# Tower kernel: GpSimd's plane copies moved ahead of both powers, and planes ahead of z on the SP queue

## The chip, the cores and the metric

One core of one Trainium2 chip. The metric is the device time of the program in microseconds (us); lower is better. Three runs of the kernel before gave 215.62, 215.81 and 216.56, median 215.81.

## The reference, cut to what matters

x is (8, 750, 80) in float32. Three stages, with B = 8 batches and T = 746 rows of C = 128 channels each:

```python
h = tok(x)                                   # 5-tap context product, relu, batch norm over all rows
h = h + attn(layernorm(h))                   # softmax(z z^T) z, per batch, 746 x 746
h = h + ffn(layernorm(h))                    # Haar split of h, gelu MLP on its low band, Haar merge
```

The batch norm needs all batches before the first row of h exists. From there on each batch is on its own: its first layer norm gives z, the scores z z^T and their exponentials give e, e times z (with a column of ones for the denominator) gives the attention, added to h it is h2; the second layer norm gives n.

## The kernel before, in words

Everything stays in SBUF. A batch's 746 rows are taken as even and odd rows (par 0 and 1), each in 3 tiles of up to 128 rows: NT = 6 tiles of 128x128 a batch. The engines run lists written out by hand, tied by semaphores.

**Context stage** (0 to about 48 us): products (L441), relu, statistics; y holds all batches with channels on the partitions.

**Attention stage** (about 52 to 186 us). TensorE, for batch b: six `scores` (L556 to L558), which need the transposed z of b (`zt_in`), then six `attend` (L573). ScalarE: six exponentials (L780), `split_hi` of z(b+1) (L786), `second_norm` of b-1 (n, L795), `copy_ll`, and `normalise_halves` (h_pl, L766). VectorE, for batch b (L1057 to L1070), in this order: `add_attention(b-1)` (L965 reciprocal; L971 three times a half: PSUM times rden plus h; L976, six statistics of h2), `second_moments(b-1)` (six small instructions, L996 to L1007), `first_stats(b+1)` (L988, L984 for batches 1 and 2), `first_moments(b+1)`, `second_offsets(b-1)` (L1019), `first_norm(b+1)` (z, L1044, six tiles, then z_split, L1049, twice), `band(b-1)` (L1025 to L1033, needs n), `residual(b-1)` (r, L1053, raises `r_ok`, which starts at 1, to b+1). VectorE's and TensorE's batches 2 to 5 are a loop of the hardware; 0, 1, 6 and 7 are written out.

The powers that both layer norms need (variance to the power -1/2) are GpSimd's: L376 for the second norm, L380 for the first.

**h by rows.** h comes out of the batch norm by channels and is needed by rows. For batches 1 and 2 TensorE transposes it. For batches k + 2, k = 1 to 5, it goes another way: ScalarE writes h_pl (L766), GpSimd's `split_h(k)` copies its 32-bit words into two planes of 16-bit halves (L362, two copies), the SP queue transposes each plane by DMA (L299), and GpSimd's `merge_h(k)` puts the halves together into r (L369, two copies). `first_stats(k+2)` waits for that (`h_merged`).

**GpSimd's list** (L373 to L385): for each b the power of `second_moments(b-1)`, the power of `first_moments(b+1)`, `split_h(b+1)`, `merge_h(b)`.

**SP's list** in this stage (L287 to L299): for each b the two transposes of z_split(b) into zt (L290), then the two of the planes of k = b (L299), which wait for `split_h(b)` and for `merge_h(b-1)`.

**MLP and stores** (about 186 us on): `hidden`, `gelu`, `project`, `finish`, stores.

z is read from SBUF (r) for batches 3 to 7 and from PSUM (h_ps) for batches 1 and 2:

```python
nc.vector.tensor_scalar(z[u][:, i, 0:C], h_ps[:, i, :] if isinstance(b, int) and b < 3 else h(b, i),
                        ln_mean[:, NT + i:NT + i + 1], ln_rstd[:, NT + i:NT + i + 1], ALU.subtract, ALU.mult)
```

Of the kernel before, what the change touches and what calls it, by code (L numbers as in the profile page):

```python
# [13 lines left out]
B, L, D = 8, 750, 80  # L14
# [37 lines left out]
def tower_kernel(nc, x, tok_w, tok_b, tok_gamma, tok_beta, fc1_w, fc1_b, fc2_w, fc2_b, consts, out):  # L52
    ctx = ExitStack()
    with ctx:
# [52 lines left out]
        h_halves = sb("h_halves", [C, 2, NT * P], U16)  # L107
        ht_halves = sb("ht_halves", [P, 2, NT, C], U16)
# [111 lines left out]
        h_pl_ok, h_halves_ok = sem("h_pl_ok"), sem("h_halves_ok")  # L220
        ht_in, h_merged = sem("ht_in"), sem("h_merged")
# [28 lines left out]
        @block.sync  # L250
        def _(sp):
            def load_x(b, u):
                sp.dma_start(xin[u][:, 0:NB - 1, 0:PF], x_v[b, 0:FULL, :].rearrange("(j p) n -> p j n", p=P))\
                  .then_inc(x_in[u], 16)
                sp.dma_start(xin[u][0:XROWS[-1], NB - 1, 0:PF], x_v[b, FULL:NPX, :]).then_inc(x_in[u], 16)

                for s in range(1, SPAN):
                    sp.dma_start(xin[u][:, 0:NB - 1, P + s * PB:P + (s + 1) * PB],
                                 x_v[b, s:s + FULL, P:PF].rearrange("(j p) n -> p j n", p=P)).then_inc(x_in[u], 16)
                at = x_v[b, FULL + 1:FULL + 2, P:PF].offset  # L260
                sp.dma_start(xin[u][0:ROWS[-1], NB - 1, PF:XW].rearrange("p (s n) -> p s n", n=PB),
                             bass.AP(tensor=x.tensor, offset=at, ap=[[PF, ROWS[-1]], [PF, SPAN - 1], [1, PB]]))\
                  .then_inc(x_in[u], 16)

            load_x(0, 0)
            load_x(1, 1)
            sp.dma_start(bias_c[:, :], tok_b.rearrange("(p a) -> p a", a=1)).then_inc(bias_in, 16)
            sp.wait_ge(x_tr, 1)
            load_x(2, 0)
            sp.dma_start(interp2, consts[:, 0:P]).then_inc(cst_in, 16)  # L270
            sp.dma_start(half2, consts[:, P:2 * P]).then_inc(half_in, 16)
            sp.dma_start(fc1_rows[:, :, :], fc1_w.rearrange("(k p) c -> p k c", p=P)).then_inc(fc_in, 16)
            sp.dma_start(fc2_rows[:, :], fc2_w).then_inc(fc_in, 16)
            sp.wait_ge(x_tr, 2)
            load_x(3, 1)
            for col, src in ((gamma_c, tok_gamma), (beta_c, tok_beta)):
                sp.dma_start(col[:, :], src.rearrange("(p a) -> p a", a=1)).then_inc(col_in, 16)
            for k in range(KC):
                sp.dma_start(fc1_bias[:, k:k + 1], fc1_b[P * k:P * k + P].rearrange("(p a) -> p a", a=1))\
                  .then_inc(col_in, 16)  # L280
            sp.dma_start(fc2_bias[0:CH, :], fc2_b.rearrange("(p a) -> p a", a=1)).then_inc(col_in, 16)
            with sp.Fori(2, B // 2) as i:
                for u in range(2):
                    sp.wait_ge(x_tr, 2 * i + u - 1)
                    load_x(2 * i + u, u)

            for b in range(1, B):  # L287
                for par in range(2):
                    sp.wait_ge(z_split_ok, 2 * b - 1 + par)
                    sp.dma_start_transpose(zt[:, par, :, :].rearrange("c h (j p) -> c (h j) p", p=P),  # L290
                                           z_split[:, par, :, :, :].rearrange("p h j c -> p (h j c)"))\
                      .then_inc(zt_in, 16)
                k = b
                if k <= B - 3:
                    for half in range(2):
                        sp.wait_ge(h_halves_ok, 2 * k - 1 + half)
                        if k > 1:
                            sp.wait_ge(h_merged, k - 1)
                        sp.dma_start_transpose(ht_halves[:, half, :, :], h_halves[:, half, :]).then_inc(ht_in, 16)  # L299

            def store_blocks(b):
                sp.dma_start(out_v[b, 0:FULL, :].rearrange("(j p) n -> p j n", p=P),
                             r[:, b, 0:NB - 1, :, :].rearrange("p j t c -> p j (t c)")).then_inc(out_done, 16)

            def store_rest(b):
                sp.dma_start(out_v[b, FULL:NP, :],
                             r[0:ROWS[-1], b, NB - 1, :, :].rearrange("p t c -> p (t c)")).then_inc(out_done, 16)

            with sp.Fori(0, B - 1) as b:
                sp.wait_ge(o_ok, b + 1)  # L310
                store_blocks(b)
                store_rest(b)
            sp.wait_ge(out_done, 32 * (B - 1))
            sp.wait_ge(stored_last, 32)


        @block.gpsimd
        def _(pool):
            pool.memset(shift_c[:, :], SHIFT).then_inc(cleared, 1)
            pool.memset(minus_half[:, :], -0.5)  # L320
            pool.memset(wpad[:, 0:D], 0.0)
            pool.memset(wpad[:, D + TAPS * D:], 0.0).then_inc(cleared, 1)
            for u in range(2):
                pool.memset(xa_hi[u][:, NPX:NPX + 1].bitcast(FP32), 0.0)
                pool.memset(xa_lo[u][:, NPX:NPX + 1].bitcast(FP32), 0.0)
                pool.memset(xb_hi[u][:, NP:NPE].bitcast(FP32), 0.0)
                pool.memset(xb_lo[u][:, NP:NPE].bitcast(FP32), 0.0)
            pool.memset(y[:, B * T:], 0.0)
            pool.memset(zt[:, :, :, NPE:], 0.0)
            pool.memset(e[:, :, T:], 1.0)  # L330
            pool.memset(u_sb[0][:, NPE:], 0.0)
            pool.memset(u_sb[1][:, NPE:], 0.0).then_inc(r_ok, 1)
            for u in range(2):
                pool.memset(z[u][:, :, C:C + 1], 1.0).then_inc(cleared, 1)


            pool.wait_ge(half_in, 16)
            pool.tensor_tensor(spread, half2, half2, ALU.add).then_inc(spread_ok, 1)

            pool.wait_ge(bn_step, 2)  # L340
            pool.tensor_tensor(bn_rstd[:, :], bn_var[:, :], minus_half[:, 0:1], ALU.pow).then_inc(bn_rstd_ok, 1)


            for par in (1, 0):
                lo, hi = NT + NB * par, NT + NB * par + NB
                pool.wait_ge(ln0_step, 5 if par == 1 else 11)
                pool.tensor_tensor(ln_rstd[:, lo:hi], ln_var[:, lo:hi], minus_half[:, 0:NB], ALU.pow)\
                    .then_inc(rstd0_ok, 1)

            pool.wait_ge(folded_ok, 1)  # L350
            pool.wait_ge(zt_lo_ok, 1)
            pool.tensor_tensor(fc1_lo[:, :], fc1_raw, fc1_hi[:, :].bitcast(FP32), ALU.subtract)\
                .then_inc(fold_ok, 1)

            def split_h(k):

                pool.wait_ge(h_pl_ok, k)
                if k > 1:
                    pool.wait_ge(ht_in, 32 * (k - 1))
                pairs = h_pl[:, :, :].rearrange("c a n -> c (a n)").bitcast(U16).rearrange("c (n two) -> c n two", two=2)  # L360
                for half in range(2):
                    pool.tensor_copy(h_halves[:, half, :], pairs[:, :, half]).then_inc(h_halves_ok, 1)  # L362

            def merge_h(k):

                pool.wait_ge(ht_in, 32 * k)
                pairs = h_all(k + 2).bitcast(U16).rearrange("p t j (c two) -> p t j c two", two=2)
                for half in range(2):
                    last = pool.tensor_copy(pairs[:, :, :, :, half],  # L369
                                            ht_halves[:, half, :, :].rearrange("p (t j) c -> p t j c", t=2))  # L370
                last.then_inc(h_merged, 1)

            for b in range(B + 1):  # L373
                if b > 0:
                    pool.wait_ge(ln2_step, LN_STEPS * (b - 1) + 5)
                    pool.tensor_tensor(ln_rstd[:, 0:NT], ln_var[:, 0:NT], minus_half[:, 0:NT], ALU.pow)\  # L376
                        .then_inc(rstd2_ok, 1)
                if b < B - 1:
                    pool.wait_ge(ln1_step, LN_STEPS * b + 5)
                    pool.tensor_tensor(ln_rstd[:, NT:], ln_var[:, NT:], minus_half[:, 0:NT], ALU.pow)\  # L380
                        .then_inc(rstd1_ok, 1)
                if b + 3 < B:
                    split_h(b + 1)
                if 0 < b and b + 2 < B:
                    merge_h(b)  # L385


        @block.tensor
# [865 lines left out]
```

## Time and profile before

| | |
|---|---|
| median of 3 runs | 215.81 us |
| the profiled execution | 216.07 us, of which the span (first to last instruction) 214.3 us |
| granted TensorE clock | 0.999 of full speed |
| busy: TensorE | 194.8 us, 91% |
| busy: VectorE | 138.9 us, 65% |
| busy: ScalarE | 121.3 us, 57% |
| busy: GpSimd | 42.8 us, 20% |

Times within the profile count from the span's start. In its rows PE is TensorE, PEld its weight loads, DVE VectorE, ACT ScalarE, POOL GpSimd, SPq the queue of SyncE; "us" behind the start is how long an instruction, or an unbroken run of xN alike, lasted. What stands in brackets is the idle time of the engine before it and what ended it. A wait is put down to the semaphore that came last.

### The profile page before, as it was taken

How to read it: one execution, taken by the hardware profiler on the slowest of the kernel's cores; microseconds unless marked ns; L12 is line 12 of the kernel's file. 1: busy time of each engine (PE TensorE's matmuls, PEld its weight loads, DVE VectorE, ACT ScalarE, POOL GpSimd, SP SyncE). 2: the span in 40 equal slices, each digit the busy share in tenths (PEclk: the TensorE clock that was granted, in tenths of full speed). 3: DMA queues.
4: the chain of work that ended last, by engine and by line, in shares of the span. 5: the costliest groups of instructions: out<-in, count | busy, mean ns of one | idle time of the engine just before them, and what ended most of it. 6: DMA issues, size and time to landing. Idle time of an engine off the chain costs nothing.

```text
span 214.3 us, 4053 instructions
## 1 busy us (share of the span) xinstructions
PE 194.8 (91%) x1354; PEld 159.6 (74%) x1354; DVE 138.9 (65%) x462; ACT 121.3 (57%) x216; POOL 42.8 (20%) x63
## 2 busy tenths in 40 slices
PE   7999999989899999995997699499699999999992
PEld 3899999965479689694596489279479689866561
DVE  1454434458265777876976969697695836279894
ACT  2453344336766767918736753582585598369630
POOL 2000000013222371280073056026022020020000
PEclk9999999999999999999999999999999999999999
DMA  5553530000003305103301500700301200004246
GB/s 146 117 137 66 121 67 0 0 2 0 2 3 73 73 3 111 39 3 74 73 3 37 110 2 0 147 0 0 73 2 26 51 2 3 0 0 143 87 135 211
DMA packets 34216, 11.46 MB, mean 53 GB/s; under 512 B 27128, under 2 KB 34136, under 8 KB 34200
## 3 DMA queue, kind: packets, MB, share of 16 engines
q1 hardware_dynamic: 33510, 10.61, 22.0%
q10 hardware_dynamic: 690, 0.65, 0.9%
q8 instruction: 8, 0.13, 0.3%
q14 instruction: 8, 0.07, 0.1%
HBM read 3.48 MB, written 3.06 MB: 31 GB/s over the span
## 4 chain that ended last, share of the span: by engine, by line
PE 48%; DVE 30%; issue 7%; ACT 7%; POOL 4%; DMA 1%; DVEq 1%; SPq 0%; ACTq 0%
PE bank L441 16%; DVE z L1044 8%; PE bank L573 8%; ACT n L795 5%; PE bank L605 4%; POOL ln_rstd L380 4%; DVE h L971 3%; DVE ln L976 3%; PE bank L394 2%; PE bank L556 2%; PE bank L557 2%; DVE ln L988 2%; PE bank L558 2%; PE bank L592 2%; PE bank L593 2%
## 5 line engine op out<-in xcount | busy, mean ns | idle before, releaser
L573 PE MATMUL bank<-z,e 128*128 128x129 f32 (+1 forms) x576 | 68.1, 276 | 0.0
L573 PEld LDWEIGHTS bank<-z,e 128*128 128x128 f32 (+1 forms) x576 | 66.7, 190 | 0.9
L780 ACT ACTIVATE e<-bank,shift_c 128x746 f32<-128x746 f32 x48 | 42.5, 885 | 16.6 <-PE bank L558 14.4
L556 PE MATMUL bank<-zt 128*128 128x373 f16 x94 | 30.3, 323 | 11.8 <-DMA zt<-z_split 11.8
L557 PE MATMUL bank<-zt 128*128 128x373 f16 x96 | 30.9, 322 | 0.1
L558 PE MATMUL bank<-zt 128*128 128x373 f16 x96 | 30.9, 322 | 0.0
L376 POOL TENSOR_TENSOR ln_rstd<-ln_var,minus_half 128x6 f32<-128x6 f32 x8 | 10.6, 1322 | 79.7 <-DVE ln_mean L1007 79.7
L556 PEld LDWEIGHTS bank<-zt 128*128 128x128 f16 x94 | 9.2, 98 | 18.7 <-DMA zt<-z_split 12.7
L786 ACT ACTIVATE z_split<-z 128x384 f16<-128x384 f32 x14 | 7.3, 525 | 27.2 <-DVE z L1044 27.2
L832 ACT ACTIVATE g<-bank,fc_bias 128x374 f32<-128x374 f32 x32 | 15.7, 575 | 10.8 <-PE bank L593 10.8
L730 ACT ACTIVATE y<-bank,bias_c 128x373 f32 (+1 forms) x16 | 9.2, 574 | 20.0 <-PE bank L441 20.0
L1044 DVE TENSOR_SCALAR z<-r,ln_mean,ln_rstd 128x128 f32 (+1 forms) x30 | 16.4, 630 | 6.0 <-POOL ln_rstd L380 6.0
L908 DVE BATCH_NORM_STATS2 bn<-y (+1 forms) x16 | 8.8, 548 | 17.1 <-ACT y L730 17.1
L795 ACT ACTIVATE n<-h,ln_off,ln_rstd 128x128 f32<-128x128 f32 x48 | 19.3, 484 | 0.0
L971 DVE SCALAR_TENSOR_TENSOR h<-bank,rden,r 128x128 f32<-128x128 f32 x48 | 13.9, 345 | 1.5 <-DVE rden L965 0.6
L558 PEld LDWEIGHTS bank<-zt 128*128 128x128 f16 x96 | 9.4, 98 | 5.8
L557 PEld LDWEIGHTS bank<-zt 128*128 128x128 f16 x96 | 9.4, 98 | 5.4 <-DVE zt L1136 0.5
L1025 DVE TENSOR_TENSOR q<-n 128x384 f32<-128x384 f32 x8 | 4.5, 557 | 12.2 <-ACT n L795 12.2
L605 PE MATMUL bank<-g,fc_t 128*64 128x374 f32 x64 | 12.0, 491 | 0.0
L441 PE MATMUL bank<-xa_hi,w_hi 128*128 128x374 f32 x48 | 11.5, 348 | 0.5 <-ACT w_hi L712 0.5
L380 POOL TENSOR_TENSOR ln_rstd<-ln_var,minus_half 128x6 f32<-128x6 f32 x7 | 9.2, 1319 | 11.0 <-DVE ln_mean L1007 11.0
L592 PE MATMUL bank<-ll_t,fc_hi 128*128 128x374 f32 x32 | 11.3, 355 | 0.0
(144 smaller groups left out, 313.9 us busy)
## 6 DMA issues: line engine op xcount, KB each, us to landing
out<-r SPq DMA_DIRECT2D x7, 256.0 KB
xin<-in_x SPq DMA_DIRECT2D x8, 160.0 KB
out<-r SPq DMA_DIRECT2D x7, 117.0 KB
xin<-in_x SPq DMA_DIRECT2D x8, 74.4 KB
xin<-in_x SPq DMA_DIRECT2D x16, 32.0 KB
fc_rows<-in_L_ffn_fc_w SPq DMA_DIRECT2D x1, 256.0 KB, 3.0
out<-r ACTq DMA_DIRECT2D x1, 256.0 KB
xin<-in_x SPq DMA_DIRECT2D x8, 29.2 KB
```

The costliest lines, as they stand in the source:

```text
L380: pool.tensor_tensor(ln_rstd[:, NT:], ln_var[:, NT:], minus_half[:, 0:NT], ALU.pow)\
L441: last = nc.tensor.matmul(y_ps[:, par, 0:NPE], lhs, rhs, start=(k == 0), stop=(k == 3 * (SPAN + 1) - 1))
L556: nc.tensor.matmul(dst, w_hi_z, zt[:, par, 0, 0:NP], start=True, stop=False)
L557: nc.tensor.matmul(dst, w_hi_z, zt[:, par, 1, 0:NP], start=False, stop=False)
L558: last = nc.tensor.matmul(dst, w_lo_z, zt[:, par, 0, 0:NP], start=False, stop=True)
L573: last = nc.tensor.matmul(o_ps[:, par, j * (C + 1):(j + 1) * (C + 1)], e[0:rows, k, tile_cols(i):tile_cols(i) + P], z[zu][0:rows, k, :], s ...
L605: last = nc.tensor.matmul(u_ps[rows, u, 0:NPE], fc2_t[:, k, :], g[u][:, k, :], start=(k < 2), stop=(k >= KC - 2))
L780: nc.scalar.activation(e[:, i, 0:T].rearrange("p (a n) -> p a n", a=2), s_bufs[i % 3 if b >= 2 else i % 2], ACT.Exp, bias=shift_c[:, :]).t ...
L795: last = nc.scalar.activation(n[:, i, :], h2[:, i, :], ACT.Identity, bias=ln_off[:, i:i + 1], scale=ln_rstd[:, i:i + 1])
L832: nc.scalar.activation(g[u][:, k, :], f_ps[:, k, 0:NPE], ACT.Gelu, bias=fc1_bias[:, k:k + 1]).then_inc(g_ok, 1)
L971: last = nc.vector.scalar_tensor_tensor(h2[:, i, :], ov[:, j, 0:C], rden[:, i:i + 1], h(b, i), ALU.mult, ALU.add)
L1044: last = nc.vector.tensor_scalar(z[u][:, i, 0:C], h_ps[:, i, :] if isinstance(b, int) and b < 3 else h(b, i), ln_mean[:, NT + i:NT + i + 1 ...
```

## The change

In GpSimd's loop the split of the next planes and the merge of these move from the end of an iteration to its start, ahead of both powers, behind a new wait for `r_ok` >= b. The first split stays behind the first power (b = 0). On SP the planes' transposes of batch b go ahead of z's for b = 2 to 5; for b = 1 they stay behind.

```diff
--- before.py
+++ after.py
@@ SP queue @@
-            for b in range(1, B):
+            def transpose_z(b):
                 for par in range(2):
                     sp.wait_ge(z_split_ok, 2 * b - 1 + par)
                     sp.dma_start_transpose(zt[:, par, :, :].rearrange("c h (j p) -> c (h j) p", p=P),
                                            z_split[:, par, :, :, :].rearrange("p h j c -> p (h j c)"))\
                       .then_inc(zt_in, 16)
-                k = b
-                if k <= B - 3:
-                    for half in range(2):
-                        sp.wait_ge(h_halves_ok, 2 * k - 1 + half)
-                        if k > 1:
-                            sp.wait_ge(h_merged, k - 1)
-                        sp.dma_start_transpose(ht_halves[:, half, :, :], h_halves[:, half, :]).then_inc(ht_in, 16)
+
+            def transpose_halves(k):
+                for half in range(2):
+                    sp.wait_ge(h_halves_ok, 2 * k - 1 + half)
+                    if k > 1:
+                        sp.wait_ge(h_merged, k - 1)
+                    sp.dma_start_transpose(ht_halves[:, half, :, :], h_halves[:, half, :]).then_inc(ht_in, 16)
+
+            transpose_z(1)
+            transpose_halves(1)
+            for b in range(2, B):
+                if b <= B - 3:
+                    transpose_halves(b)
+                transpose_z(b)
@@ GpSimd @@
             for b in range(B + 1):
+                if 0 < b and b + 2 < B:
+                    pool.wait_ge(r_ok, b)
+                    if b + 3 < B:
+                        split_h(b + 1)
+                    merge_h(b)
                 if b > 0:
                     pool.wait_ge(ln2_step, LN_STEPS * (b - 1) + 5)
                     pool.tensor_tensor(ln_rstd[:, 0:NT], ln_var[:, 0:NT], minus_half[:, 0:NT], ALU.pow)\
@@
                     pool.wait_ge(ln1_step, LN_STEPS * b + 5)
                     pool.tensor_tensor(ln_rstd[:, NT:], ln_var[:, NT:], minus_half[:, 0:NT], ALU.pow)\
                         .then_inc(rstd1_ok, 1)
-                if b + 3 < B:
-                    split_h(b + 1)
-                if 0 < b and b + 2 < B:
-                    merge_h(b)
+                if b == 0:
+                    split_h(1)
```

## Rows read from the trace of the kernel before

**Rows 1.** The page: chain of waits that ended last, by engine

```profile
PE 48%; DVE 30%; issue 7%; ACT 7%; POOL 4%; DMA 1%; DVEq 1%; SPq 0%; ACTq 0%
```

**Rows 2.** List of waits (total, times, longest us), and TensorE's timeline, scores' first matmuls

```profile
PE bank L556 <- DMA zt<-z_split: 11.8, 5, 3.2
...
84.75 0.32 PE L556 MATMUL bank<-zt 128*128 128x373 f16 x1
...
102.03 0.33 PE L556 MATMUL bank<-zt 128*128 128x373 f16 x1 [2.91 <-DMA zt<-z_split]
...
168.39 0.33 PE L556 MATMUL bank<-zt 128*128 128x373 f16 x1 [0.45 <-DMA zt<-z_split]
```

**Rows 3.** VectorE's timeline, one round of its loop: start us, us

```profile
101.98 0.95 DVE L1053 TENSOR_TENSOR r<-h,n 128x768 f32 x1
...
105.19 1.26 DVE L976 BATCH_NORM_STATS2 ln<-h 128x6 f32<-128x128 f32 x6
106.48 0.17 DVE L996 TENSOR_TENSOR ln_dif<-ln 128x6 f32<-128x6 f32 x1
...
110.98 3.96 DVE L1044 TENSOR_SCALAR z<-r,ln_mean,ln_rstd 128x128 f32 x6 [1.21 <-POOL ln_rstd L380]
...
119.51 0.95 DVE L1053 TENSOR_TENSOR r<-h,n 128x768 f32 x1
```

**Rows 4.** VectorE's timeline, z and residual of other rounds

```profile
84.23 0.95 DVE L1053 TENSOR_TENSOR r<-h,n 128x768 f32<-128x768 f32 x1
...
93.47 3.95 DVE L1044 TENSOR_SCALAR z<-r,ln_mean,ln_rstd 128x128 f32 x6 [1.21 <-POOL ln_rstd L380]
...
146.02 2.93 DVE L1044 TENSOR_SCALAR z<-r,ln_mean,ln_rstd 128x128 f32 x6 [1.21 <-POOL ln_rstd L380]
...
153.52 0.95 DVE L1053 TENSOR_TENSOR r<-h,n 128x768 f32 x1
...
162.16 1.63 DVE L1044 TENSOR_SCALAR z<-r,ln_mean,ln_rstd 128x128 f32<-128x128 f32 x6 [1.21 <-POOL ln_rstd L380]
...
168.35 0.95 DVE L1053 TENSOR_TENSOR r<-h,n 128x768 f32<-128x768 f32 x1
```

**Rows 5.** GpSimd's timeline, batch 1 and one iteration of the loop

```profile
73.46 1.33 POOL L376 TENSOR_TENSOR ln_rstd<-ln_var,minus_half 128x6 f32<-128x6 f32 x1 [3.51 <-DVE ln_mean L1007]
76.23 1.32 POOL L380 TENSOR_TENSOR ln_rstd<-ln_var,minus_half 128x6 f32<-128x6 f32 x1 [1.45 <-DVE ln_mean L1007]
...
107.29 1.32 POOL L376 TENSOR_TENSOR ln_rstd<-ln_var,minus_half 128x6 f32<-128x6 f32 x1 [10.41 <-DVE ln_mean L1007]
...
110.83 1.59 POOL L362 COPY h_halves<-h_pl 128x768 uint16<-128x768 uint16 x2
112.36 2.03 POOL L369 COPY r<-ht_halves 128x768 uint16<-128x768 uint16 x2
```

**Rows 6.** Timelines of SP's queue and ScalarE; time of a plane's transpose from issue to landing

```profile
69.21 2.54 SPq L299 DMA_TRANSPOSE ht_halves<-h_halves  x2
80.47 2.54 SPq L290 DMA_TRANSPOSE zt<-z_split  x2
...
100.57 1.30 ACT L766 ACTIVATE h_pl<-y,bn_shift,bn_scale 128x384 f32<-128x384 f32 x2
...
DMA to landing us min/median/max: 2.8/2.8/2.9
```

**Rows 7.** Lines of VectorE (duration ns min/median/max, first and last start), and timelines near 11 us

```profile
L1044 DVE TENSOR_SCALAR z<-bank,ln_mean,ln_rstd x12: 406/410/416, 62.9 to 79.2; 128x128 f32<-128x128 f32 x12
...
L1049 DVE TENSOR_TENSOR z_split<-z,z_split x14: 544/557/1346, 64.8 to 164.4; 128x384 f16<-128x384 f32 x14
...
L899 DVE TENSOR_TENSOR xa_lo<-bank,xa_hi x8: 548/549/550, 6.9 to 38.2; 128x375 fp32r<-128x375 f32 x8
...
11.12 0.40 POOL L338 TENSOR_TENSOR spread<-half 128x128 f32<-128x128 f32 x1 [9.30 <-DMA half<-in_consts]
...
11.33 0.55 DVE L899 TENSOR_TENSOR xa_lo<-bank,xa_hi 128x375 fp32r<-128x375 f32 x1 [1.49 <-ACT xb_hi L725]
```

## The prediction

> **What bounds the kernel now.** I read the chain of waits first. TensorE has 48% of it and VectorE 30% [rows 1], so neither engine bounds the whole run; the stage has to be looked at. The list of waits says where TensorE stops in the attention part: five times, 11.8 us in all, it waits for the transposed z of the next batch [rows 2]. Batch 2's scores start at 84.75 with no wait, batch 7's after only 0.45. So batches 3 to 6 hold some 11.3 us of idle TensorE, and z sets their pace.
>
> VectorE's timeline then shows what makes z late. I measure a round of VectorE from the end of one `residual` (L1053) to the end of the next. The round from 102.93 (101.98 + 0.95) to 120.46 lasts 17.53 [rows 3]. It has three parts: 8.05 to the start of z, 3.96 for the six z instructions, 5.52 from their end to the end of `residual` (z_split, ScalarE's n, band). In the last round before the end, 154.47 to 169.30, the same six instructions take 1.63 and the round 14.83 [rows 4]. What differs is GpSimd: at 110.83, right behind the first power, it starts two copies of L362 (1.59), then two of L369 (2.03), until 114.39 [rows 5], and z runs from 110.98 to 114.94. In the round with L369's two copies alone z takes 2.93; with none, 1.63 [rows 4]. So four copies cost z 2.33 (3.96 less 1.63), two cost 1.30.
>
> **Part 1, z without the copies beside it.** The copies of iterations 2, 3, 4 and 5 of GpSimd's loop leave z. z falls from 3.95, 3.96, 3.96 and 2.93 to 1.63 each [rows 3, 4]: 2.32 + 2.33 + 2.33 + 1.30 = 8.28 us off VectorE's rounds. (Batch 2's z reads PSUM and is no part of it.) Nothing absorbs it: the part behind z is 5.52 with a slow z and 5.52 or 5.51 with a fast one [rows 3, 4], so it moves with z's end. TensorE needs about 14.35 a batch: from 84.75 to 99.1, where its wait of 2.91 for batch 3 begins [rows 2]. The other parts of a round are 8.29 + 5.52 in the first round of the loop, 8.05 + 5.52 in the three behind it (I read the first of them) and 7.69 + 5.51 in the last, which isn't in the loop [rows 3, 4]. With z at 1.63 the rounds are 15.44, three of 15.20, and 14.83. All are above 14.35; VectorE stays the bound and TensorE takes nothing of the 8.28 away.
>
> **Part 2, where the copies go.** Iteration b now waits for `r_ok` >= b, the end of `residual(b-2)`. Behind that wait on GpSimd stand split, merge, the second-norm power and the first-norm power; `second_offsets` and `first_norm` on VectorE wait for the powers. Four copies take 3.56 (110.83 to 114.39). The power L376 starts at 107.29 now, 4.36 after `residual`'s end at 102.93. A semaphore from VectorE reaches GpSimd in about 0.1, and there are two more waits, so I put the copies at 0.1 to 3.7 behind `residual`: the power has 0.65 to spare and costs nothing. If each L369 copy grew by 0.3, the cover would be used up.
>
> Inputs of the copies: h_pl for split(4) is ready at 101.87 [rows 6] against `residual`'s end at 102.93; both follow ScalarE's n, so the 1.06 between them stays. Stats of batch b+2 need merge(b) only a round later. Nothing there.
>
> **Part 3, what the copies now stand beside.** They cover L965 twice (PSUM), L971 six times (PSUM, with h from SBUF) and L976 six times (one SBUF input), and then reach L996. No row of before has L971 or L976 beside a copy; the bounds are these. Below, 0: z from PSUM takes 406 to 416 ns [rows 7] with a copy beside it or none (batch 2's six stand beside the copies that follow the power of 76.23 [rows 5], batch 1's beside nothing), and the L899 that starts at 11.33, beside a GpSimd operation on SBUF that lasts from 11.12 to 11.52, has the 548 to 550 ns of all its kind although it reads PSUM and SBUF as L971 does [rows 7]. Nothing is removed from these instructions, so there is no gain. Above, the price that z paid, 2.33 a round. I take 0, since L899 has L971's kinds of operand; L976 has no such witness. L1049, two inputs from SBUF, does get held: 1346 at the most where 557 is the median [rows 7]. L996 is of that kind, and it starts 3.55 after `residual`'s end (106.48) [rows 3] against copies until 3.7. Between 0 and a whole copy (1.06) I take 0.15, in three rounds: +0.45. In the fourth, merge alone ends at 2.1 and meets none.
>
> The Trainium skill ("SBUF — State Buffer", section on SBUF's two separate sides) says that GpSimd and VectorE lock one shared pair of ports for a whole instruction, and that VectorE needs it in a 2-port mode or with two SBUF inputs. By that rule L971 and L976 are free and the sum stays as it is. The Trainium skill ("Perfetto Trace Analysis", section on optimizing Scalar/DVE operations) warns that work shared out between those two engines may not help, as they share a read port; taken for every VectorE instruction that is my second rival.
>
> **Part 4, iteration 1 pays.** `r_ok` >= 1 holds from the start, so split(2), merge(1) go ahead of both powers in batch 1. They wait for the transposes of split(1): issued on SP from 69.21 to 71.75, the second at about 70.5, landing 2.8 later: 73.3 to 73.4 [rows 6]. Copies until 73.4 + 3.56 = 76.96. The powers wait behind them: L376 to 76.96 instead of 73.46, L380 to 76.96 + 1.3 = 78.2 instead of 76.23 [rows 5]. Some small two-input instructions of VectorE (75.4 to 76.2) interleave with the last copies; they are done before 78.2, but may stretch a copy. I take 2.1, between 1.97 and 2.5. The whole round behind it waits (z(2), n(0), residual(0)): +2.1. TensorE's spare time at 84.75 is about 0.2, and it would be late with or without that.
>
> **Part 5, SP.** Planes(k) (two issues, 2.54) now stand ahead of z(k), and wait for split(k) and merge(k-1). For k = 2: copies done 77.0, issues until 79.5; z(2) comes at 80.47 now [rows 6] and at about 82.3 then (1.97 later, less what z_split gains). For k = 3 and on: copies done 3.7 after `residual`, issues until 6.3, landed by 7.8; z's first transpose comes at 8.05 plus more than 2. Nothing; were merge later by 3 us, SP would hold z back.
>
> **Sum.** +2.1 - 8.28 + 0.45 = -5.73 us, at batch 7's scores (168.39 to 162.7) and unchanged to the end, as nothing behind it is touched. Profiled execution: 216.07 us about a span of 214.3 (1.8 outside). The three runs have a median of 215.81, 0.26 below it. So 210.3 against the former, **210.1** against the latter.
>
> **Rivals.**
> 1. Only L976 is held by the merge copies. Merge runs from 1.6 to 3.7 behind `residual`, L976 from 2.26 to 3.52 (105.19 and 106.45 less 102.93 [rows 3]). The first waits till about 2.65, the second till 3.7, four more follow at 0.21 (1.26 / 6): it ends at 4.75, 1.2 late, three times: +3.6 - 0.45 = 3.15. Time 213.2. For it: L976 reads SBUF, like the slowed z. Against it: L899 reads a tensor from SBUF too and wasn't held. 10%.
> 2. **Slower:** every VectorE instruction that reads SBUF is held, L971 and L976 alike. Place: the first 3.7 us behind `residual` in four rounds. Price: z's, 2.32 + 2.33 + 2.33 + 1.30 = 8.28, which takes back part 1 whole (L996 is then late anyway), and 2.1 of part 4 stays: 217.9. It decides from a hold of (8.28 - 2.1) / 4 = 1.5 us a round. For it: the copies slowed both z and L1049. Against it: L899. 9%.
> 3. Part 4 is smaller or larger. If nothing of it reached the end (a slack in batch 1 that I don't see), 208.0; if VectorE's moments were starved and z came 4 late, 212.0. 9%.
> 4. The wait on `r_ok` has no effect because planes or h_pl come late, so that copies fall on z again, and the powers stand behind them: +3.5 a round, far slower. Margins of 1.06 and 7 us speak against it. 2%.
>
> The forecast itself has 70%, 209.3 to 211.2 (part 4 by 1.9 to 2.6, L996 by 0 to 0.3 a round, the runs' own scatter of 0.5).
>
> **How the numbers follow.** Half a per cent, 1.1 us, is about what a measurement of this kernel tells from no change. Faster (under 214.7): forecast, rivals 1 and 3, less a little for a mixture of 1 and 2: 0.85. Within it: 0.06, a partial hold of L971. Slower: rival 2 less the mixtures, and rival 4: 0.09. The range leaves out rival 2, rival 4 and the far end of rival 3: 208.8 to 213.8.
>
> **What would show it.** Each step has a row afterwards:
> - z of batches 3 to 6 at 1.63 (part 1). If it is over 2.5, copies still stand beside it.
> - Copies from 0.1 to 3.7 behind each `residual`, L376 4.36 to 4.5 behind it (part 2).
> - L971 as long as before, L976's six at 1.26 (part 3). 1.5 us more in a round is rival 2; 1.2 in L976 alone is rival 1.
> - L380 of batch 1 at 78.2 to 78.7 (part 4), and batch 2's scores at about 86.4 (82.3, the second issue 1.3 later, 2.8 to land) in place of 84.75.
> - TensorE's waits for z: about 0.8 us each in batches 3 to 6, and about 1.5 at batch 2.
> - SP issues planes(k) before z(k) is ready (part 5).
> The prediction is wrong if z stays slow, if the loop's rounds are over 15.7, or if time appears behind 162.7 that wasn't behind 168.39.

## The result, and the profile after

The changed kernel takes **209.22 us** (209.15, 209.21, 209.23, 210.19) against 215.81: ratio 0.970, 95% interval 0.966 to 0.974. The profiled execution has a span of 207.4 against 214.3. The prediction said 210.1, between 208.8 and 213.8; its own band for the forecast, 209.3 to 211.2, was just missed, by 0.1.

In the rows of the changed kernel GpSimd's lines are 7 to 12 higher than before (split L369, merge L376, the powers L388 and L392), VectorE's and TensorE's 10 higher (z L1054, residual L1063, statistics of h2 L986, first of the small instructions L1006).

VectorE's timeline of the changed kernel, z and `residual` of the rounds that [rows 3, 4] show for before:

```profile
79.18 2.00 DVE L1054 TENSOR_SCALAR z<-bank,ln_mean,ln_rstd 128x128 f32<-128x128 f32 x6 [1.12 <-POOL ln_rstd L392]
...
85.73 0.95 DVE L1063 TENSOR_TENSOR r<-h,n 128x768 f32<-128x768 f32 x1
...
94.97 1.63 DVE L1054 TENSOR_SCALAR z<-r,ln_mean,ln_rstd 128x128 f32 x6 [1.21 <-POOL ln_rstd L392]
...
101.15 0.95 DVE L1063 TENSOR_TENSOR r<-h,n 128x768 f32 x1
...
102.36 0.87 DVE L981 SCALAR_TENSOR_TENSOR h<-bank,rden,r 128x128 f32<-128x128 f32 x3 [0.16 <-DVE rden L975]
...
104.36 1.26 DVE L986 BATCH_NORM_STATS2 ln<-h 128x6 f32<-128x128 f32 x6
105.65 0.17 DVE L1006 TENSOR_TENSOR ln_dif<-ln 128x6 f32<-128x6 f32 x1
...
116.34 0.95 DVE L1063 TENSOR_TENSOR r<-h,n 128x768 f32 x1
...
140.50 1.63 DVE L1054 TENSOR_SCALAR z<-r,ln_mean,ln_rstd 128x128 f32 x6 [1.21 <-POOL ln_rstd L392]
...
161.49 0.95 DVE L1063 TENSOR_TENSOR r<-h,n 128x768 f32<-128x768 f32 x1
```

z takes 1.63 in every batch from 3 on, where [rows 3, 4] have 3.95, 3.96 and 2.93. From the end of `residual(0)` (86.68) to that of `residual(5)` (162.44) VectorE needs 75.76; before it was 84.12 (85.18 to 169.30). That is 8.36 less, and z alone makes 8.28. Behind `residual` nothing is longer with the copies beside it: three L981 (L971 of before) take 0.87, six L986 (L976) their 1.26 [rows 3], and L1006 starts 3.55 behind the end of `residual` (102.10) as before. L971 in the kernel before, with no copy beside it:

```profile
103.19 0.87 DVE L971 SCALAR_TENSOR_TENSOR h<-bank,rden,r 128x128 f32<-128x128 f32 x3 [0.16 <-DVE rden L965]
```

GpSimd's timeline of the changed kernel, to be held against [rows 5] (residual's end is at 102.10):

```profile
61.04 1.32 POOL L392 TENSOR_TENSOR ln_rstd<-ln_var,minus_half 128x6 f32<-128x6 f32 x1 [4.71 <-DVE ln_mean L1017]
...
72.98 1.60 POOL L369 COPY h_halves<-h_pl 128x768 uint16<-128x768 uint16 x2 [3.50 <-DMA ht_halves<-h_halves]
74.52 2.00 POOL L376 COPY r<-ht_halves 128x768 uint16<-128x768 uint16 x2
76.46 1.32 POOL L388 TENSOR_TENSOR ln_rstd<-ln_var,minus_half 128x6 f32<-128x6 f32 x1
77.76 1.31 POOL L392 TENSOR_TENSOR ln_rstd<-ln_var,minus_half 128x6 f32<-128x6 f32 x1
...
102.17 1.59 POOL L369 COPY h_halves<-h_pl 128x768 uint16<-128x768 uint16 x2 [7.30 <-DVE r L1063]
103.70 2.01 POOL L376 COPY r<-ht_halves 128x768 uint16<-128x768 uint16 x2
106.47 1.32 POOL L388 TENSOR_TENSOR ln_rstd<-ln_var,minus_half 128x6 f32<-128x6 f32 x1 [0.76 <-DVE ln_mean L1017]
```

and the power of batch 0 in the kernel before:

```profile
61.50 1.32 POOL L380 TENSOR_TENSOR ln_rstd<-ln_var,minus_half 128x6 f32<-128x6 f32 x1 [4.71 <-DVE ln_mean L1007]
```

Two things are to be read. In batch 1 the powers stand behind the copies with no idle time between, and from the first L392 (61.04) to the next (77.76) it is 16.72, where the kernel before has 14.73 (61.50 to [rows 5]'s 76.23): **1.99 is paid**. In the loop the copies run from 0.07 to 3.61 behind `residual`, and GpSimd then idles 0.76 before its power.

TensorE's waits for z, the changed kernel (list of waits):

```profile
PE bank L566 <- DMA zt<-z_split: 5.3, 6, 1.4
```

It was 11.8 [rows 2]; of the 5.3, batch 2 has 1.36, which is new, and the batches behind it 0.8 to 1.1 each.

The balance in the profiles: rounds -8.36, batch 1 +1.99, and the stage ahead of attention ended 0.46 earlier in this execution (61.04 against 61.50), with the rounding -6.9 in the span. The 0.46 does not come from the change, which touches nothing ahead of 61: the same point lies between 60.9 and 61.9 in the profiles of the experiments. In a later comparison on another chip the changed kernel had 210.05 against 216.09, which is 6.0 less.

### The profile page after: what moved, and what is told of

It reads as the page before. It is cut to its first block, busy times and chain, and to the rows that moved or that the text cites. A ratio compares the mean times of both kernels' runs of the same rounds, so it can differ in the third digit from the quotient of the medians.

```text
span 207.4 us, 4054 instructions
## 1 busy us (share of the span) xinstructions
PE 194.5 (94%) x1354; PEld 159.2 (77%) x1354; DVE 130.7 (63%) x462; ACT 120.8 (58%) x216; POOL 42.5 (20%) x63
## 4 chain that ended last, share of the span: by engine, by line
PE 42%; DVE 29%; ACT 9%; POOL 8%; issue 7%; DMA 3%; DVEq 1%; SPq 0%; POOLq 0%; ACTq 0%
PE bank L451 16%; DVE z L1054 6%; ACT n L805 6%; POOL ln_rstd L392 4%; PE bank L615 4%; PE bank L583 4%; DVE h L981 3%; DVE ln L986 3%; DVE ln L998 2%; PE bank L602 2%; PE bank L404 2%; PE bank L603 2%; DVE r L1063 2%; PE bank L567 2%; POOL h_halves L369 2%
## 5 line engine op out<-in xcount | busy, mean ns | idle before, releaser
L388 POOL TENSOR_TENSOR ln_rstd<-ln_var,minus_half 128x6 f32<-128x6 f32 x8 | 10.6, 1322 | 42.0 <-DVE ln_mean L1017 42.0
L981 DVE SCALAR_TENSOR_TENSOR h<-bank,rden,r 128x128 f32<-128x128 f32 x48 | 13.9, 345 | 1.5 <-DVE rden L975 0.6
L369 POOL COPY h_halves<-h_pl 128x768 uint16<-128x768 uint16 x10 | 8.0, 825 | 31.3 <-DVE r L1063 22.3
L1054 DVE TENSOR_SCALAR z<-r,ln_mean,ln_rstd 128x128 f32 (+1 forms) x30 | 8.2, 343 | 6.0 <-POOL ln_rstd L392 6.0
L376 POOL COPY r<-ht_halves 128x768 uint16<-128x768 uint16 x10 | 10.0, 1047 | 7.3 <-DVE r L1063 7.3
```

What stands on the lines that cost most here:

```text
L981: last = nc.vector.scalar_tensor_tensor(h2[:, i, :], ov[:, j, 0:C], rden[:, i:i + 1], h(b, i), ALU.mult, ALU.add)
L1054: last = nc.vector.tensor_scalar(z[u][:, i, 0:C], h_ps[:, i, :] if isinstance(b, int) and b < 3 else h(b, i), ln_mean[:, NT + i:NT + i + 1 ...
```

## The experiments

The theory: z's instructions read and write SBUF and are held by GpSimd's copies; L971 and L976 are not; so the copies are free behind `residual`, and cost only where they stand ahead of the first-norm power (batch 1) or beside instructions with two inputs from SBUF. (L976 too reads one tensor from SBUF and writes to SBUF; what sets z apart from it, the theory does not say.) Rivals: the gain is SP's order; the wait on `r_ok` does nothing; the copies cost something spread out in their new place; batch 1 pays nothing.

**1. GpSimd's order alone.** The diffs of runs 1 to 3 are written with the two functions of the changed kernel; `transpose_z` and `transpose_halves` hold what stood in the loop before.

```diff
(changed kernel, SP)
-            transpose_z(1)
-            transpose_halves(1)
-            for b in range(2, B):
-                if b <= B - 3:
-                    transpose_halves(b)
-                transpose_z(b)
+            for b in range(1, B):
+                transpose_z(b)
+                if b <= B - 3:
+                    transpose_halves(b)
```

> GpSimd's list as changed, SP's as before (z(k) ahead of planes(k)). My theory: the planes of k then land about 1.5 us behind the end of residual(k-2) (z's issue + 2.54 + 1.27 + 2.8), so the copies of iterations 2 to 4 start 1.5 late, reach over the six small two-input instructions of the second moments, and hold them; the second-norm power starts 0.8 late. About 1 us a round, three rounds: 212.2 us (211.2 to 213.2), with z still at 1.63. Rival, that the order on SP doesn't matter because GpSimd's new order alone makes the gain: 209.2.

Measured: 214.72 us, ratio 0.994 (0.992 to 0.996). The mechanism was the one expected and its price was sized 2.5 us too low. VectorE's timeline of this kernel behind `residual` (L999 is the first of the small instructions, L1004 the third):

```profile
103.09 0.95 DVE L1056 TENSOR_TENSOR r<-h,n 128x768 f32 x1
...
106.29 1.26 DVE L979 BATCH_NORM_STATS2 ln<-h 128x6 f32<-128x128 f32 x6
107.58 0.95 DVE L999 TENSOR_TENSOR ln_dif<-ln 128x6 f32<-128x6 f32 x1
108.46 0.16 DVE L1001 TENSOR_TENSOR ln_sum<-ln 128x12 f32<-128x12 f32 x1
108.65 0.85 DVE L1004 SCALAR_TENSOR_TENSOR ln_sq<-ln_dif 128x6 f32<-128x6 f32 x1
```

and GpSimd's beside it:

```profile
105.99 1.59 POOL L362 COPY h_halves<-h_pl 128x768 uint16<-128x768 uint16 x2 [9.18 <-DMA ht_halves<-h_halves]
107.52 2.01 POOL L369 COPY r<-ht_halves 128x768 uint16<-128x768 uint16 x2
```

The copies start 1.95 behind `residual` (104.04), where the changed kernel has 0.07, as they wait for the planes to land, so that merge stands beside the second moments. An instruction on six elements a partition that takes 0.17 alone lasts 0.95, and another 0.85: two of them, one for each merge copy, cost 1.46, and the round from 104.04 to 120.69 is 16.65 instead of 15.19. I had reckoned with 1, and expected 212.2 (211.2 to 213.2). So the order on SP is not an extra: without it GpSimd's order keeps only 1.3 us (216.06 to 214.72) of the 6.6.

**2. SP's order alone.**

```diff
(kernel before, SP)
-            for b in range(1, B):
-                transpose_z(b)
-                if b <= B - 3:
-                    transpose_halves(b)
+            transpose_z(1)
+            transpose_halves(1)
+            for b in range(2, B):
+                if b <= B - 3:
+                    transpose_halves(b)
+                transpose_z(b)
```

> SP's list as changed, GpSimd's as before. My theory: z stays at 3.96 beside the copies, and z's transposes now wait for planes(k), which wait for merge(k-1): 1.5 us later in batches 3 to 5 and some 3.4 in batch 2. TensorE's scores start that much later, but VectorE's round of 17.5 is longer than TensorE's 14.35 by more than that, so it is hidden: 215.8 us (215.5 to 216.5). Rival, that part of the gain of the change is SP's order by itself: under 215.

Measured: 217.96 us, ratio 1.007 (1.004 to 1.010); its ten executions spread from 215.53 (mean granted clock 0.989) to 218.12 (0.976). The mean clock alone does not set the time, as the kernel before has executions of 216.4 and 216.5 at 0.976. The expectation missed by 2. The rival, that SP's order makes gain, falls too. The profile is of an execution of 217.80. Busy time by stretch (the stretch and its length; PE, PEld, DVE, ACT, POOL busy, each with its count; then the granted clock, the DMA share and GB/s):

```profile
86.00:88.00 2.00, 0.00 (x0) 0.00 (x0) 1.87 (x9) 0.00 (x0) 0.00 (x0) 0.63 0.74 142
88.00:90.00 2.00, 1.63 (x6) 0.82 (x7) 1.59 (x11) 0.00 (x0) 0.90 (x1) 0.50 0.00 0
90.00:92.00 2.00, 2.00 (x8) 0.96 (x7) 1.69 (x11) 0.88 (x1) 0.81 (x2) 0.50 0.01 4
92.00:94.00 2.00, 2.00 (x10) 1.02 (x9) 0.96 (x2) 1.03 (x2) 2.00 (x3) 0.67 0.00 0
94.00:96.00 2.00, 2.00 (x14) 1.25 (x13) 2.00 (x3) 1.87 (x3) 2.00 (x3) 1.00 0.00 0
```

TensorE waited 3.88 us for batch 2's z, and behind that its granted clock was 0.50, the lower of its two levels (1.2 GHz against 2.4), until some 93. Batch 2 then ended at 105.0 instead of 99.1, and VectorE was held up twice behind it:

```profile
98.03 1.03 DVE L1056 TENSOR_TENSOR z_split<-z,z_split 128x384 f16<-128x384 f32 x2 [1.03 <-ACT z_split L793]
...
105.20 0.18 DVE L972 RECIPROCAL rden<-bank 128x3 f32<-128x3 f32 x1 [0.73 <-PE bank L580]
```

First ScalarE is late with its part of z_split, as it still had the exponentials of batch 2 to do (until 97.59); then `attend` itself is late. The rounds to 103.35 and 121.68 have 18.60 and 18.33 where before had 17.75 and 17.53. My reckoning that 3.4 late is hidden by rounds of 17.5 left the clock out. An estimate of what it did: in the kernel before the exponentials of a batch end 6.78 behind the start of its scores (84.75 to 91.53), which from 88.37 gives 95.15, ahead of z's first half; here they took 9.22.

**3. SP's order in batches 3 to 5 alone**, to separate batch 2's wait from the order as such.

```diff
(run 2, SP)
+            transpose_z(2)
+            transpose_halves(2)
-            for b in range(2, B):
+            for b in range(3, B):
```

> The kernel before with SP's new order for batches 3 to 5 alone; in batch 2 planes stay behind z. My theory of the run with the whole new order: its loss came from batch 2, where TensorE waited 3.88 us, the granted clock fell to 0.50 for some 6 us behind it, and attend(2) ended late enough for VectorE to wait for it; the 1.5 us by which z's transposes are late in batches 3 to 5 are hidden, as VectorE's rounds are 17.5. Then this kernel takes the time of before: 215.9 us (215.5 to 216.4), ratio 1.000 (0.998 to 1.002). Rival, that every batch with planes ahead of z costs: over 216.8.

Measured: 216.29 us, ratio 1.002 (1.000 to 1.004). Nearly the time of before; the median is not over 216.8, though three of its ten executions are, at 217.0 to 217.3. In the profile (an execution of 215.51) TensorE waits 4.60 for batch 3's z and 3.12 for batch 5's, and the granted clock falls to 0.50 behind both:

```profile
104.00:106.00 2.00, 2.00 (x8) 1.02 (x7) 1.93 (x11) 0.86 (x1) 0.00 (x0) 0.50 0.00 0
...
138.00:140.00 2.00, 1.88 (x7) 0.92 (x8) 1.82 (x9) 0.00 (x0) 0.00 (x0) 0.50 0.00 0
```

VectorE's rounds are 17.75, 17.50, 17.50 and 16.48 all the same, as before (17.75, 17.53, 17.52, 16.49). So nearly all of run 2's 1.9 was batch 2's, where TensorE has no time to spare (no wait at 84.75 in [rows 2]); planes ahead of z, and the lower clock behind them, cost little in the batches behind it while VectorE's rounds are long.

**4. Without the wait on r_ok.**

```diff
(changed kernel, GpSimd)
-                    pool.wait_ge(r_ok, b)
```

> The changed kernel without the wait on r_ok. My theory: the copies of iterations 3 and 4 start when h_pl is ready, 1.1 us earlier, beside the residual L1063, which has two inputs from SBUF and is held until a copy ends, about 0.75 each; those of iteration 2 start in the residual and lose at most 0.3; those of iteration 5 need no h_pl and fall on z again, 1.3. Sum +2.8: 212.0 us (211 to 212.6). Rival, that the wait is no more than an order that the data force anyway: 209.2. A third: that earlier copies leave more room ahead of the powers: under 209.

Measured: 212.26 us, ratio 0.981 (0.978 to 0.984), as the theory has it. VectorE's timeline of this kernel: two rounds with a longer `residual`, then z of batch 5 beside a merge; and GpSimd's copies beside the first `residual`:

```profile
101.90 1.58 DVE L1062 TENSOR_TENSOR r<-h,n 128x768 f32 x1
...
117.71 1.58 DVE L1062 TENSOR_TENSOR r<-h,n 128x768 f32 x1
...
127.33 2.93 DVE L1053 TENSOR_SCALAR z<-r,ln_mean,ln_rstd 128x128 f32 x6 [1.21 <-POOL ln_rstd L391]
...
101.84 2.32 POOL L369 COPY h_halves<-h_pl 128x768 uint16<-128x768 uint16 x2 [6.22 <-ACT h_pl L775]
```

`residual`, two inputs from SBUF, takes 0.63 more twice, and z the 1.30 of [rows 4]'s 2.93: 2.56 together, and the rounds are 2.54 longer than the changed kernel's. The hold works both ways: the two split copies last 2.32 here and not 1.59, and where `residual` (86.48 to 87.43) starts ahead of them (86.75), it keeps its 0.95 and they take 2.13. The wait orders nothing that the data need; it keeps the copies off `residual` and z.

**5. merge(1) behind the powers.** Split(2) stays ahead; a second buffer lets planes(2) go out before merge(1).

```diff
(changed kernel)
+        ht_halves = [sb(f"ht_halves{v}", [P, 2, NT, C], U16) for v in range(2)]
...
-                    if k > 1:
-                        sp.wait_ge(h_merged, k - 1)
-                    sp.dma_start_transpose(ht_halves[:, half, :, :], h_halves[:, half, :]).then_inc(ht_in, 16)
+                    if k > 2:
+                        sp.wait_ge(h_merged, k - 2)
+                    sp.dma_start_transpose(ht_halves[k % 2][:, half, :, :], h_halves[:, half, :]).then_inc(ht_in, 16)
...
-                    merge_h(b)
+                    if b > 1:
+                        merge_h(b)
...
+                if b == 1:
+                    merge_h(1)
```

> The changed kernel with merge(1) behind both powers of iteration 1 (split(2) stays ahead of them) and two buffers for the transposed planes, so that planes(2) need not wait for merge(1). My theory: the first-norm power of batch 1 goes back by about 1.9 us (start 76.3 instead of 78.2, in the time of the kernel before) and the whole run with it: 207.3 us (207.0 to 207.7). merge(1) then stands beside z from PSUM, which isn't held. Rival, that what iteration 1 pays is hidden in batch 1: 209.2.

Measured: 207.77 us, ratio 0.960 (0.958 to 0.963). Run again beside the changed kernel on one chip:

> The changed kernel as it is, beside the next one on the same chip. Both theories of iteration 1 expect the ratio of 0.970 again (0.967 to 0.973).

> The version with merge(1) behind the powers and two buffers again, beside the changed kernel on the same chip, to set the difference between them clear of the chip's. If what iteration 1 pays is the wait of the first-norm power, 1.3 to 2.0 us less than the changed kernel (ratio 0.960 to 0.964); if the earlier difference was the chip's, none.

Measured: 210.05 for the changed kernel, ratio 0.971 (0.969 to 0.973); 208.19 for this version, ratio 0.963 (0.961 to 0.965): 1.86 less. GpSimd's timeline of the first of these runs:

```profile
61.64 1.32 POOL L393 TENSOR_TENSOR ln_rstd<-ln_var,minus_half 128x6 f32<-128x6 f32 x1 [4.71 <-DVE ln_mean L1020]
...
76.45 1.32 POOL L393 TENSOR_TENSOR ln_rstd<-ln_var,minus_half 128x6 f32<-128x6 f32 x1
77.73 2.00 POOL L376 COPY r<-ht_halves 128x768 uint16<-128x768 uint16 x2
```

14.81 from power to power, against 16.72 in the changed kernel and 14.73 before: 1.91 back, and 1.86 in the time. Batch 1's delay was on the path, whole.

**6. Two buffers and nothing else.** The diff is that of run 5 without its last two changes.

> The changed kernel with two buffers for the transposed planes and nothing else. My theory: planes(2) then go out before merge(1), but z(2) did not wait for them, so nothing changes: 209.3 us (209.0 to 209.6), ratio 0.970. Rival, that the gain of merge(1) behind the powers came from the buffers and not from the place of merge(1): 207.5, ratio 0.960.

Measured: 209.90 us, ratio 0.971 (0.968 to 0.974), that of the changed kernel. The buffers alone give nothing; it is merge(1)'s place.

**7. Split behind the powers, merge ahead.**

```diff
(changed kernel, GpSimd; SP issues planes(k) behind z(k) for k over 2)
-                    if b + 3 < B:
-                        split_h(b + 1)
+                    if b == 1:
+                        split_h(2)
...
+                if 1 < b and b + 3 < B:
+                    split_h(b + 1)
```

> The changed kernel, but split(3) to split(5) stay behind both powers as in the kernel before; merge keeps its place ahead of them, and SP issues planes(k) behind z(k) for k over 2. My theory: z stands beside two split copies and takes 1.63 + 1.03 = 2.66 in batches 3 to 5 (the 2.33 of four copies less the 1.30 of two merges); merge starts at 1.65 behind the residual and touches the second moments, 0.17 a round in four rounds (as in the fourth round of the run with SP's old order). Sum +3.8 on the changed kernel: 213.0 us (212.3 to 213.8). Rival, that the merges alone made z slow (they write and read more): 209.9.

Measured: 212.84 us, ratio 0.987 (0.984 to 0.989). VectorE's timeline of this kernel, z in one round:

```profile
111.29 2.54 DVE L1057 TENSOR_SCALAR z<-r,ln_mean,ln_rstd 128x128 f32 x6 [1.21 <-POOL ln_rstd L393]
```

and GpSimd's beside it:

```profile
111.14 1.59 POOL L370 COPY h_halves<-h_pl 128x768 uint16<-128x768 uint16 x2
```

z has 2.54 (2.66 was expected): 0.91 for two split copies, where two merge copies cost 1.30 [rows 4]. So both kinds of copy hold z, split by 0.46 a copy and merge by 0.65, 2.21 of the 2.33 of all four.

**8. Copies of two elements.** This kernel leaves out nearly all of the planes' copying: h of batches 3 to 7 is zero. Lists, waits and transposes stay.

```diff
(changed kernel, GpSimd)
-                    pool.tensor_copy(h_halves[:, half, :], pairs[:, :, half])
+                    pool.tensor_copy(h_halves[:, half, 0:2], pairs[:, 0:2, half])
...
-                    last = pool.tensor_copy(pairs[:, :, :, :, half], ...)
+                    last = pool.tensor_copy(pairs[:, 0, 0, 0:2, half], ht_halves[:, half, 0, 0:2])
```

> The changed kernel with all lists and waits as they are, but each plane copy of GpSimd cut to two elements, and r (batches 3 to 7) and the planes set to zero at the start; so h of batches 3 to 7 is left out. My theory: all that the changed kernel still pays for the copies is iteration 1's wait, about 2.0: 207.3 us (206.9 to 207.7), rounds of 15.4 and 15.2 as in the changed kernel. Rival, that the copies cost more in their new place (port or memory, spread over L971 and L976, too little to see in one row): under 206.5, rounds under 15.0.

Measured: 207.59 us, ratio 0.961 (0.958 to 0.964). `residual` in this kernel:

```profile
84.41 0.95 DVE L1064 TENSOR_TENSOR r<-h,n 128x768 f32<-128x768 f32 x1
...
99.84 0.95 DVE L1064 TENSOR_TENSOR r<-h,n 128x768 f32 x1
...
115.00 0.95 DVE L1064 TENSOR_TENSOR r<-h,n 128x768 f32 x1
```

Its rounds are 15.43 and 15.16; with the full copies they are 15.42 and 15.19. So in their new place the copies cost the loop under 0.05 a round, and run 5 (ratio 0.960 and 0.963) has already reached what there is to gain from them.

**9. VectorE's loop written out**, on top of run 5, to see what bounds the rounds now.

```diff
(run 5, VectorE)
-            with dve.Fori(1, B // 2 - 1) as i:
+            for i in range(1, B // 2 - 1):
```

> The version with merge(1) behind the powers and two buffers for the planes, and VectorE's loop over batches 2 to 5 written out. My theory: VectorE bounds the rounds, so what its loop costs (the rounds of 15.4 and 15.2 against 14.81 of the round that is written out, register operations ahead of L971 and L988) comes off whole: 0.6 + 3 times 0.38 = 1.7, near TensorE's 14.35: ratio to the kernel before 0.952 to 0.954, 205.6 us (205.2 to 206.2). Rival, that TensorE bounds the rounds now: no change from the version with the loop, ratio 0.9604.

Measured: 206.76 us, ratio 0.957 (0.954 to 0.960), the best of all. The gain is less than expected (205.2 to 206.2): the rounds are 15.07, 14.93, 14.93 and 14.80, and 1.2 came off in the profile where I expected 1.7. VectorE's timeline of this kernel, one round:

```profile
99.58 0.95 DVE L1066 TENSOR_TENSOR r<-h,n 128x768 f32<-128x768 f32 x1
...
103.84 0.27 DVE L1009 TENSOR_TENSOR ln_dif<-ln 128x6 f32<-128x6 f32 x1
```

and GpSimd's merge beside it:

```profile
102.13 2.02 POOL L376 COPY r<-ht_halves 128x768 uint16<-128x768 uint16 x2
```

VectorE now comes to L1009 at 3.31 behind `residual` instead of 3.55, ahead of the copies' end (104.15), and is held by 0.1; the first z has 1.78 for 1.63. The term that the prediction booked for the changed kernel turns up here. The missing 0.5 lies in the first three rounds: they are 0.27, 0.13 and 0.13 longer than the fourth, where merge alone ends early. L1009 is held by 0.1 in each of the three, and the first z is 0.15 longer with no copy beside it, for a reason that was not looked for. TensorE still waits 2.2 for z in all, so it does not bound the rounds yet.

## Why the prediction was right

**Part 1 (8.28 off z)** held to the hundredth in z's rows, and 8.36 in the rounds. That it is the copies beside z and nothing else is shown from three sides: run 7 gives back 0.91 a batch by putting two of four there, run 4 gives back 1.30 in one batch, run 8 takes nearly all of the copying away and finds the same rounds. TensorE took nothing of it: 0.8 to 1.1 of wait are left a batch.

**Part 2** held: 0.07 to 3.61 behind `residual`, 0.76 spare (I had 0.65). The cover that it named is thin, and run 1 shows what it costs when gone, 1.46 a round.

**Part 3** held for L971 and L976, which I had put at 0 against a bound of 2.33, on the strength of one L899 in the trace. L976 had no witness, so its 0 had no row behind it; it reads one input from SBUF and keeps its 1.26. The term of **0.45 for L996** was the one that missed: it measured 0 (0.17 long, and 3.55 behind `residual`), since the copies ended at 3.61 and not 3.7. It is an edge of a tenth: run 9 crosses it.

The Trainium skill ("SBUF — State Buffer", section on SBUF's two separate sides) has the shared pair held "for the whole instruction", against VectorE's 2-port modes and its instructions with two SBUF inputs. By that rule the traces agree: z (1.63 to 2.54 or 2.93), `residual` (0.95 to 1.58) and L999 (0.17 to 0.95) are held, L976 (1.26) isn't, nor is L971. In size the rows show less than the whole of a copy: z lost 2.33 beside copies that last 3.56. Which of the two kinds z is, no trace shows; it has one tensor from SBUF, as L976 has, and no run changed its form. The warning of the Trainium skill ("Perfetto Trace Analysis", section on optimizing Scalar/DVE operations) about work moved between the two engines, taken for every VectorE instruction in my rival 2, did not come true for L971 and L976.

**Part 4** was booked at 2.1 and measured 1.99 in the changed kernel; run 5 takes 1.86 of it back. The power L392 starts at 77.76, which with the 0.46 of the earlier start is the forecast 78.2. **Part 5** held (planes(3) issued at 90.4, z at 97.1), and runs 1 to 3 show that the order on SP is needed with GpSimd's new order and harmful without it, in batch 2.

The sum came 0.9 short of the measured 6.6: 0.45 that L996 did not pay, 0.1 each from part 4 and from the rounds, and some 0.2 left over, for which the scatter of the stage ahead is large enough (0.46 in the profiles); on the second chip the difference was 6.0, so a scatter of some 0.3 either way is in these figures.

Of the rivals, 1 and 2 fall by L976's and L971's rows, 3 by run 5, and 4 by the copies' starts.

## What to carry to other kernels

Ask of every GpSimd operation not when it is free but which VectorE instructions stand beside it, and with what operands: z from PSUM, the multiply-add with one tensor from PSUM and one from SBUF (L971) and the statistics from SBUF (L976) lost nothing here; z from SBUF to SBUF lost 0.46 to 0.65 a copy, and instructions with two inputs from SBUF lost up to 0.8 to a copy that had started ahead of them, tiny ones too. When such work is moved ahead in an engine's list, pace it by a wait on the instruction behind which it fits, and move what feeds it on its queue too; either half alone gave 0.6% or a loss. Treat the first iteration by itself: what is idle time in the loop was the critical path there, and cost a quarter of the gain.

## What the runs showed of the hardware that I had not expected

An instruction on 128x6 elements was held for nearly the length of a copy, 0.95 against 0.17, twice in one chain (run 1), so the price does not follow the size of what is held.

TensorE's granted clock fell to 0.50 behind a wait of 3.88 (run 2), and batch 2 ended 5.9 later than before although its z came only 3.6 later; in the kernel before three waits of 2.91 to 3.16 show no stretch below 1.00. In run 3 it fell to 0.50 behind a wait of 4.60 and behind one of 3.12, so the length of the wait alone does not tell whether it falls; what does was not tried. Nor does a fall cost time by itself: both of run 3's were hidden by VectorE's rounds.
